# Down projection in one pass over the full output width, with half of the sums accumulated in memory by DMA

## What was changed

The two passes over column halves become one pass over all 2048 columns, in sixteen groups of 1024 rows of the contraction (`hs`), each again in eight steps of two token tiles. A tile now takes four PSUM banks, and 8 blocks of 4 matmuls instead of 16 blocks of 2. VectorE adds the left 1024 columns to the sums in SBUF as before. The right 1024 columns are copied to a staging buffer and stored to the output by a DMA on GpSimd's queue, which for every group but the first adds to what is in memory. Each slice of `intT` is loaded once instead of twice. The activation buffers are guarded by TensorE's count and no longer by VectorE's.

```diff
-    WdV = [R1[:, 0:16384], R1[:, 16384:32768]]
-    ist = [scrv(22528, 4096, BF16), scrv(30720, 4096, BF16)]
-    ps_d = [PS[:, 0:1024], PS[:, 1024:2048]]
+    WdVh = [R1[:, 0:16384], R1[:, 16384:32768]]
+    stgB = [scrv(22528, 1024, F32), scrv(26624, 1024, F32)]
+    ist = [scrv(30720, 2048, BF16), scrv(34816, 2048, BF16)]
+    ps_c = [PS[:, 0:2048], PS[:, 2048:4096]]
...
-    def emit_deq_C(hh, sup):
+    def emit_deq_C(hs):
...
         t_s = em.dma("gpsimd", R4[:],
-                     bass.AP(dsc_d.tensor, sup * 1024 * H + hh * 1024,
-                             [[H, 128], [128 * H, 8], [1, 1024]]),
+                     bass.AP(dsc_d.tensor, hs * 512 * H,
+                             [[H, 128], [128 * H, 4], [1, 2048]]),
                      sem="LDS", wait=[("DV", scl_guard)])
...
-            iw = [("DV", ist_guard[tpp])] if ist_guard[tpp] else []
+        iw = [("PE", ist_guard[tpp])] if ist_guard[tpp] else []
...
+        t_i = em.dma("sync", ist[tpp][:, 0:1024],
+                     bass.AP(intT_h.tensor, (hs * 8) * 128 * T + tp2 * 256,
+                             [[T, 128], [128 * T, 4], [1, 256]]),
+                     sem=isem, wait=iw)
+        t_j = em.dma("gpsimd", ist[tpp][:, 1024:2048],
+                     bass.AP(intT_h.tensor, (hs * 8 + 4) * 128 * T + tp2 * 256,
+                             [[T, 128], [128 * T, 4], [1, 256]]),
+                     sem=jsem, wait=iw)
+        for sub in range(2):
+            tt = tp2 * 2 + sub
+            tpd = tt % 2
+            for i in range(8):
+                for h2 in range(4):
...
+                    em.on("tensor", lambda t, ...: t.matmul(
+                        ps_c[tpd][:, h2 * 512:(h2 + 1) * 512],
+                        ist[tpp][:, i * 256 + sub * 128: i * 256 + sub * 128 + 128],
+                        WdVh[p][:, i * 2048 + h2 * 512: i * 2048 + h2 * 512 + 512],
+                        start=(i == 0), stop=(i == 7)), wait=wt, inc=inc)
...
+            else:
+                t_ev = em.on("vector", lambda v, acc_t=acc_t, tpd=tpd: v.tensor_tensor(
+                    acc_t, acc_t, ps_c[tpd][:, 0:1024], A.add), wait=[("PE", t_mm)], inc=("DV", 1),
+                      tag=f"acc_{hs}_{tt}")
+            wtb2 = [("PE", t_mm)]
+            if stb_guard[tpd]:
+                wtb2.append(("STB0" if tpd == 0 else "STB1", stb_guard[tpd]))
+            t_cpB = em.on("vector", lambda v, tpd=tpd: v.tensor_copy(stgB[tpd], ps_c[tpd][:, 1024:2048]),
+                          wait=wtb2, inc=("DV", 1), tag=f"cpB_{hs}_{tt}")
+            stb_guard[tpd] = em.dma("gpsimd", out_d[tt * 128:(tt + 1) * 128, 1024:2048], stgB[tpd],
+                                    sem="STB0" if tpd == 0 else "STB1", wait=[("DV", t_cpB)],
+                                    **({"accum_op": A.add} if hs > 0 else {}))
+            if hs == 15:
+                em.dma("sync", out_d[tt * 128:(tt + 1) * 128, 0:1024], acc_t,
+                       sem="STO0" if tpd == 0 else "STO1", wait=[("DV", t_ev)])
+            psd_guard[tpd] = t_cpB
+        ist_guard[tpp] = t_mm
```

More of the change, by code:

```diff
@@ L34, in __init__ @@
         self.cnt = {}
-        for s in ("LDC", "LD2", "LDR", "LDX0", "LDX1", "LDW0", "LDW1", "PE", "DV", "AC", "PO", "ST", "STX0", "STX1", "LDB0", "LDB1", "LDS", "STI", "LDI0", "LDI1", "STO0", "STO1", "STF0", "STF1", "LDJ0", "LDJ1"):
+        for s in ("LDC", "LD2", "LDR", "LDX0", "LDX1", "LDW0", "LDW1", "PE", "DV", "AC", "PO", "ST", "STX0", "STX1", "LDB0", "LDB1", "LDS", "STI", "LDI0", "LDI1", "STO0", "STO1", "STF0", "STF1", "LDJ0", "LDJ1", "STB0", "STB1"):
             self.cnt[s] = 0
@@ L864, in build @@
     accF = R2[:].bitcast(F32)
-    WdV = [R1[:, 0:16384], R1[:, 16384:32768]]
-    ist = [scrv(22528, 4096, BF16), scrv(30720, 4096, BF16)]
-    ps_d = [PS[:, 0:1024], PS[:, 1024:2048]]
+    WdVh = [R1[:, 0:16384], R1[:, 16384:32768]]
+    stgB = [scrv(22528, 1024, F32), scrv(26624, 1024, F32)]
+    ist = [scrv(30720, 2048, BF16), scrv(34816, 2048, BF16)]
+    ps_c = [PS[:, 0:2048], PS[:, 2048:4096]]
+    ac_b = bstate["psg"]
+    dv_b = bstate["psu"]
     valset_guard_c = [pe_b, pe_b]
     ist_guard = [0, 0]
-    psd_guard = [0, 0]
-    cstate = {"sto_bar": None}
+    psd_guard = [None, None]
+    stb_guard = [0, 0]
     first_ci = [True, True]
-    def emit_deq_C(hh, sup):
-        nonlocal uglobal, scl_guard
-        p = sup % 2
+    def emit_deq_C(hs):
+        nonlocal scl_guard
+        p = hs % 2
         bsem = "LDB0" if p == 0 else "LDB1"
         t_b = em.dma("sync", R3u8[:, p * 8192:(p + 1) * 8192],
-                     bass.AP(dby_d.tensor, sup * 1024 * H + hh * 1024,
-                             [[H, 128], [128 * H, 8], [1, 1024]]),
+                     bass.AP(dby_d.tensor, hs * 512 * H,
+                             [[H, 128], [128 * H, 4], [1, 2048]]),
                      sem=bsem, wait=[("DV", extr_guard[p])])
         t_s = em.dma("gpsimd", R4[:],
-                     bass.AP(dsc_d.tensor, sup * 1024 * H + hh * 1024,
-                             [[H, 128], [128 * H, 8], [1, 1024]]),
+                     bass.AP(dsc_d.tensor, hs * 512 * H,
+                             [[H, 128], [128 * H, 4], [1, 2048]]),
                      sem="LDS", wait=[("DV", scl_guard)])
@@ L889, in emit_deq_C, with emit_deq_C_pair @@
         return (p, t_b, bsem)
-    def emit_deq_C_pair(hh, sup, gp, dmainfo, tws):
+    def emit_deq_C_pair(hs, gp, dmainfo, tws):
         nonlocal uglobal, scl_guard
         p, t_b, bsem = dmainfo
+        kt = gp
         prs = []
[L895 to L901, removed]
+        for hc in range(2):
+            base = p * 8192 + kt * 2048 + hc * 1024
+            B8 = R3u8[:, base: base + 1024]
+            B32 = R3u8.bitcast(U32)[:, base // 4: base // 4 + 256]
+            sc_sl = R4[:, kt * 2048 + hc * 1024: kt * 2048 + (hc + 1) * 1024]
+            wl = WdVh[p][:, (2 * kt) * 2048 + hc * 1024: (2 * kt) * 2048 + (hc + 1) * 1024]
+            wh = WdVh[p][:, (2 * kt + 1) * 2048 + hc * 1024: (2 * kt + 1) * 2048 + (hc + 1) * 1024]
             prs.append((B8, B32, sc_sl, (wl, wh)))
@@ new lines, in emit_compute_C_tp @@
+    def emit_compute_C_tp(hs, p, t_w, tp2):
+        tpp = tp2 % 2
+        isem = "LDI0" if tpp == 0 else "LDI1"
+        jsem = "LDJ0" if tpp == 0 else "LDJ1"
+        iw = [("PE", ist_guard[tpp])] if ist_guard[tpp] else []
+        if first_ci[tpp]:
+            iw.append(("STI", sti_total))
+            first_ci[tpp] = False
+        t_i = em.dma("sync", ist[tpp][:, 0:1024],
[6 more added lines that the diff above has]
+                     sem=jsem, wait=iw)
+        t_mm = 0
+        for sub in range(2):
[3 more added lines that the diff above has]
+                for h2 in range(4):
+                    wt = []
+                    if i == 0 and h2 == 0:
+                        wt = [(isem, t_i), (jsem, t_j), ("DV", t_w)]
+                        if psd_guard[tpd] is not None:
+                            wt.append(("DV", psd_guard[tpd]))
+                        elif hs == 0:
+                            wt.extend([("AC", ac_b), ("DV", dv_b)])
+                    inc = ("PE", 1) if (i == 7 and h2 == 3) else None
+                    em.on("tensor", lambda t, tpd=tpd, i=i, h2=h2, p=p, tpp=tpp, sub=sub: t.matmul(
+                        ps_c[tpd][:, h2 * 512:(h2 + 1) * 512],
+                        ist[tpp][:, i * 256 + sub * 128: i * 256 + sub * 128 + 128],
+                        WdVh[p][:, i * 2048 + h2 * 512: i * 2048 + h2 * 512 + 512],
+                        start=(i == 0), stop=(i == 7)), wait=wt, inc=inc,
+                          tag=f"dn_{hs}_{tt}_{i}_{h2}")
+            t_mm = em.cnt["PE"]
+            acc_t = accF[:, tt * 1024:(tt + 1) * 1024]
+            if hs == 0:
+                t_ev = em.on("vector", lambda v, acc_t=acc_t, tpd=tpd: v.tensor_copy(
+                    acc_t, ps_c[tpd][:, 0:1024]),
+                             wait=[("PE", t_mm), ("PE", pe_b)], inc=("DV", 1), tag=f"acc0_{tt}")
+            else:
[15 more added lines that the diff above has]
+        ist_guard[tpp] = t_mm
@@ L969, in emit_compute_C_tp @@
         if tp2 == 7:
             valset_guard_c[p] = em.cnt["PE"]
-            if sup == 7:
-                cstate["sto_bar"] = [("STO0", em.cnt["STO0"]), ("STO1", em.cnt["STO1"])]
     cst = []
@@ L976, in build @@
         if s < 16:
-            cst.append([(s // 8, s % 8), emit_deq_C(s // 8, s % 8), [0, 0, 0, 0]])
+            cst.append([s, emit_deq_C(s), [0, 0, 0, 0]])
         for k in range(8):
             if s < 16 and k < 4:
-                emit_deq_C_pair(cst[s][0][0], cst[s][0][1], k, cst[s][1], cst[s][2])
+                emit_deq_C_pair(cst[s][0], k, cst[s][1], cst[s][2])
             if s >= 1:
-                (phh, psup), pdma, ptws = cst[s - 1]
-                emit_compute_C_tp(phh, psup, pdma[0], ptws[3], k)
+                phs, pdma, ptws = cst[s - 1]
+                emit_compute_C_tp(phs, pdma[0], ptws[3], k)
```

(3 more changed lines are left out.)

## The program it belongs to

```python
x = x + attention(layernorm(x))
xt = layernorm(x)                              # 2048 tokens x 2048 per core
Wg, Wu, Wd = dequant(gate), dequant(up), dequant(down)
gate, up = xt @ Wg.T, xt @ Wu.T                # 2048 x 16384
inter = gelu(gate) * up
x = x + inter @ Wd.T                           # down projection, 2048 x 2048
```

## The kernel as it stood

| what | value |
| --- | --- |
| time, median of 2 runs | 11265.14 us |
| the profiled execution, its time | 11264.73 us |
| the profiled execution, span of the slowest core | 11263.2 us |
| spans of the eight cores | 11138.1 to 11263.2 us |
| down projection, first to last matmul | 8274.7 to 11059.1 us |
| in that stretch: TensorE busy | 1980.9 of 2785 us |
| in that stretch: VectorE busy | 1359.2 of 2785 us |
| in that stretch: share of DMA engines, rate | 0.26, 70 GB/s |
| in that stretch: TensorE waiting for VectorE's eviction (L958) | 566.6 us, 48 times |

### Its profile

One profiled execution on the slowest core, in us unless ns is written; L12 is line 12 of the kernel. 1 busy time (PEld: TensorE's weight loads), 2 busy tenths in 40 slices (PEclk: granted clock), 3 DMA queues, 4 the chain that ended last, 5 costly groups with the idle time before them and its releaser, 6 DMA issues.

```text
span 11263.2 us, 104821 instructions; the slowest of 8 cores (11138.1 to 11263.2 us)
## 1 busy us (share of the span) xinstructions
PE 7605.7 (68%) x34159; PEld 3499.1 (31%) x34752; DVE 5793.1 (51%) x10080; ACT 3201.6 (28%) x3044; POOL 215.3 (2%) x230
## 2 busy tenths in 40 slices
PE   4742555555555488887778888888846776667771
PEld 2530222222222133333333333333322332223330
DVE  4147554555434555555555565555355445354531
ACT  1000111111100344444444444444233223232210
POOL 0000000000000000000000000000000000000000
PEclk9975555555577699999999999999978877888885
DMA  2200000000043211221111111111222222322225
GB/s 74 27 12 0 1 1 1 1 1 1 1 92 103 43 38 38 45 44 38 38 38 40 38 38 39 38 38 40 47 53 56 71 68 72 83 61 75 70 67 203
DMA packets 392319, 516.11 MB, mean 46 GB/s; under 512 B 12288, under 2 KB 315648, under 8 KB 381568
## 3 DMA queue, kind: packets, MB, share of 16 engines
q0 software_dynamic: 130848, 189.41, 9.8%
q1 hardware_dynamic: 260960, 319.95, 8.9%
HBM read 514.17 MB, written 117.44 MB: 56 GB/s over the span
## 4 chain that ended last, share of the span: by engine, by line
PE 27%; DVE 23%; ACT 20%; issue 19%; DMA 10%; DVEq 1%; SPq 1%; ACTq 0%; POOL 0%; POOLq 0%
PE PS L941 9%; DMA R<-uby 6%; DVE scr L716 4%; ACT scr L664 4%; PE PS L418 4%; ACT scr L669 4%; PE PS L399 4%; ACT scr L667 4%; ACT scr L665 3%; PE PS L248 3%; DVE stat L469 3%; DVE R L722 3%; ACT scr L661 3%; DVE scr L829 2%; ACT scr L660 2%
## 5 line engine op out<-in xcount | busy, mean ns | idle before, releaser
L813 PE MATMUL PS<-R 128*128 128x512 bf16 x16056 | 3589.5, 384 | 851.6 <-ACT scr L822 722.1
L941 PE MATMUL PS<-R,scr 128*128 128x512 bf16 x8028 | 1981.4, 410 | 931.6 <-DVE R L958 566.6
L813 PEld LDWEIGHTS PS<-R 128*128 128x128 bf16 x16384 | 1616.8, 99 | 2824.0 <-issue 937.0
L707 DVE SCALAR_TENSOR_TENSOR scr<-scr 128x1024 bf16<-128x1024 bf16 x768 | 941.0, 1225 | 1557.7 <-ACT scr L669 795.3
L941 PEld LDWEIGHTS PS<-R,scr 128*128 128x128 bf16 x8192 | 846.3, 104 | 2066.7 <-issue 1353.8
L661 ACT ACTIVATE scr<-scr,consN 128x1024 bf16<-128x1024 uint8 x384 | 437.9, 1140 | 3129.3 <-DVE scr L683 3129.3
L418 PE MATMUL PS<-R,scr 128*128 128x128 bf16 x2176 | 573.0, 264 | 635.4 <-DVE scr L412 556.0
L709 DVE SCALAR_TENSOR_TENSOR scr<-scr,R 128x1024 bf16<-128x1024 bf16 x768 | 935.5, 1218 | 0.0
L716 DVE SCALAR_TENSOR_TENSOR scr<-scr 128x1024 bf16<-128x1024 uint8 x768 | 903.6, 1218 | 0.0
L482 ACT ACTIVATE scr<-PS,stat,consN 128x128 bf16<-128x128 f32 (+15 forms) x256 | 321.8, 1257 | 1682.1 <-DVE stat L388 1556.1
L660 ACT ACTIVATE scr<-scr,consN 128x1024 bf16<-128x1024 uint8 x384 | 473.4, 1233 | 1087.8 <-DVE R L722 1087.8
(11 more groups left out here) (94 smaller groups left out, 4181.3 us busy)
## 6 DMA issues: line engine op xcount, KB each, us to landing
intTh<-scr SPq DMA_DIRECT2D x128, 512.0 KB, 2.7
scr<-intTh SPq DMA_DIRECT2D x128, 512.0 KB, 4.3
scr<-intTh POOLq DMA_DIRECT2D x128, 512.0 KB, 6.2
scr<-x2h SPq DMA_DIRECT2D x32, 1024.0 KB, 5.5
R<-gsc POOLq DMA_DIRECT2D x32, 1024.0 KB, 17.7
R<-usc POOLq DMA_DIRECT2D x32, 1024.0 KB, 24.1
R<-dsc POOLq DMA_DIRECT2D x16, 2048.0 KB, 18.3
scr<-x SPq DMA_DIRECT2D x16, 1024.0 KB, 5.0
```

The lines of the kernel that those rows point to most:

```text
L707: tvals[(uu, "A")] = em.on("vector", lambda vv, tm=tm: vv.scalar_tensor_tensor(tm[1], tm[2], 2.0, tm[1], A.mult, A.add), wait=wtb, inc=("D ...
L813: em.on("tensor", lambda t, pst=pst, tc=tc, lhs=lhs, rhs=rhs, kk=kk: t.matmul(pst[:, tc * 512:(tc + 1) * 512], lhs, rhs, start=(kk == 0), ...
L941: em.on("tensor", lambda t, tpd=tpd, i=i, h2=h2, p=p, tpp=tpp, sub=sub: t.matmul(ps_d[tpd][:, h2 * 512:(h2 + 1) * 512], ist[tpp][:, i * 25 ...
```

## Expected

The prediction took GpSimd's in-order queue in the down projection to decide, with loads waiting behind stores. Terms of 707, 146 and 270 us sum to 1,123 us of added time, giving 12,390 us, range 12,050 to 12,850.

## On the chip

New time over old: 1.105, so slower.

The changed kernel takes 12,581.66 us (median of 11 runs, 12,373.05 to 12,642.17) where the kernel before took 11,375.75 us in 10 runs on the same chips (11,231.5 to 11,595.03). The ratio is 1.105, with a 95% interval of 1.097 to 1.113. I read core 7 of it, where the down projection starts at 8290.0 us, only 27 us later than on the same core before (8262.7).

A forecast was written before the change was run, and what follows sets the result against it.

The forecast's parts named there:

- Steps without a dequantised pair: Down projection, TensorE-paced steps: each gains a chain of add, copy, two issues and landing, 10.4 us times 68, 707 us.
- The scale load: Down projection, group starts: following a group's last store, it delays the first dequantised pair about 18 us, 15 times: 270 us.
- Evictions in steps with a pair: Down projection, VectorE-paced steps: the chain hides, but two more evictions of 1.22 us stay, 60 times 2.4, 146 us.
- The accumulating store: GpSimd's queue in the down projection: size left open, as no row has one; a slow one lengthens every wait behind it.
- What was to be gained: Down projection: half of the activation loads and the barrier between column halves leave, mostly hidden already; no size given.

## Looking back

### Why the prediction was right

The main cause of the loss is the order on GpSimd's queue: the activation load of a step, and the scale load of a group, stand behind a store that waits for the last eviction (a copy or add by which VectorE empties PSUM), so TensorE and VectorE wait for loads that used to be issued a step or two ahead. With the changed kernel's activation and scale loads put ahead again on the same queue, and the stores and copies kept, the kernel took 1.013 of the time before, not 1.105; the down projection went from 3936 us back to 2905 us, with 2777 to 2784 us before.

The prediction named this and gave 12,390 us. The ratio of 1.105 puts the changed kernel at about 12,450 us on the first time of before (1.105 times 11,265), and the measured median was 12,582 us, both in the range of 12,050 to 12,850. Its sum, 1123 us, met 1159 us in the stage on core 7 and 1079 us on core 4, but its terms were off in both directions, and that the misses cancel so nearly is luck:

- **Steps without a dequantised pair**, forecast to grow by 10.4 us each, 707 us in all, for the chain of add, copy, two issues and landing that TensorE waits out: on core 7 they grew by 12.5 us, 849 us in all, on core 4 by 11.5 us, 781 us. The chain was sized well: TensorE stood still for 10.6 us in the mean on core 7 and 11.3 on core 4. What was missed is that TensorE comes back slower. The windows after one of these waits on core 7 (stretch, length, busy us of TensorE, weight loads, VectorE, ScalarE and GpSimd, granted clock, DMA share, GB/s) show it: the first 5 us had a granted clock of 0.50, the lower level of 1.2 GHz, and 13 matmuls; the next 5 us had 0.77 and 20, and the third 0.81:

```profile
9929.00:9934.00 5.00, 5.00 (x13) 1.76 (x12) 0.00 (x0) 0.00 (x0) 0.00 (x0) 0.50 0.00 0
9934.00:9939.00 5.00, 5.00 (x20) 2.02 (x18) 0.00 (x0) 0.00 (x0) 0.00 (x0) 0.77 0.02 3
9939.00:9944.00 5.00, 5.00 (x21) 2.07 (x20) 2.35 (x2) 0.00 (x0) 0.84 (x1) 0.81 0.03 2
```

  On core 4 the start after such a wait is as slow, but then the clock goes to 1.00:

```profile
10095.00:10100.00 5.00, 4.98 (x13) 1.83 (x14) 0.00 (x0) 0.00 (x0) 0.00 (x0) 0.54 0.00 0
10100.00:10105.00 5.00, 5.00 (x25) 2.25 (x23) 0.55 (x1) 0.00 (x0) 0.00 (x0) 1.00 0.01 3
```

  The 64 matmuls of a step take 16.7 us in the mean on core 4 and 18.5 us on core 7, where half of the steps without a pair before, which ran into each other, took 13.8 us (mean 16.4 on core 6). With plain stores, on a core with a granted clock of 0.78 in the stage, they took 16.1 us. So the slow start came with the standstill, and the further 2 us of core 7 went with that core's clock and not with the change.
- **The scale load**, forecast at 18 us for each of 15 groups, 270 us: only 14 of these loads have a store ahead, as the first is issued before the down projection has stored anything. The first pair's step grew by 14.1 us, of which 2.3 us are evictions, so 11.8 us, or 165 us for 14. VectorE did wait for these scales, 227.9 us in the 14 groups, 16.3 us each. But part of that wait replaces shorter ones for ScalarE in the same step, 2.98 and 0.78 us before its first two scalar-tensor operations in a pair whose scales are there, as ScalarE runs on meanwhile.
- **Evictions in steps with a pair**, forecast at 2.4 us each, 146 us: with both loads ahead, 59 such steps grew by 132 us. A tenth less than forecast.
- **The accumulating store**, left open as unpriced: it lands after 5.9 us and holds back the load behind it, which lands after 6.6 us where the forecast had 6.2. With plain stores in place of the accumulating ones the load landed after 4.2 us and the ratio fell to 1.078, so 200 to 300 us of the loss hang on the accumulation, through the order: with the stores left out after the first group, the down projection took 2879 to 2885 us, and with all of them behind the loads 2865 to 2909 us.
- **What was to be gained**, half of the activation loads and no barrier between halves, was called mostly hidden. With both loads ahead the stage was still 121 us longer than before, about what the evictions add, so next to nothing of that gain shows. What can be seen of it is the barrier: before, the one step across it took 36.4 us on core 6 where others of its kind took 27.8.

The Trainium skill, "PSUM — Partial Sum Buffer", section "Engine vs sequencer instructions", says that the queues of ScalarE, VectorE and GpSimdE are strictly first in, first out. The trace agrees: in the changed kernel the load at 9922.11 us starts right behind the store at 9921.57, for which the queue had waited 7.56 us on VectorE's copy, although the load needs nothing of that store. The Trainium skill's "DMA: Bandwidth & Descriptors", section "SWDGE vs HWDGE vs iDMA", adds that accumulation and a cast during a DMA can be issued from GpSimd only. Both the new stores and the scale load (f32 to bf16) are such transfers, so the order on this one queue has to be settled; by that section the plain activation load could also leave it, which no run here tried.

### What to carry to other kernels

Before a store goes on a queue, look at what stands behind it: a store waits for the last result of a step, so every load emitted after it turns from a prefetch into a wait, and if its step has no other work, compute, eviction and load run one after the other. Emit the next step's loads ahead of this step's stores; here that one move was worth 740 to 870 us of 1080 to 1160, depending on the cores compared, and moving the scale load too 157 to 195 us more. Cost the two kinds of step apart: the same chain was hidden in the steps that VectorE set and open in full in those that TensorE set.

### What the hardware showed that was not expected

An accumulating store of 512 KB to memory landed after 5.9 us and a plain one of the same shape after 3.0 us (medians). GpSimd took mostly 0.83 to 0.85 us to issue the first, and 0.53 to 0.77 us for the second. For the same 195.85 MB in the stage, the packets of GpSimd's queue took 28.0% of the 16 engines' span with accumulation and 17.3% without. The added traffic was not felt in the kernel's time: with the loads ahead, the DMA engines were busy 49% of the stage, against 17% without the stores, for 22 us of the stage.

The granted clock after a standstill of 10 to 11 us stood at 0.54 in the first 5 us on core 4 and at 0.50 on core 7 of one execution, and then rose to 1.00 on core 4 and to 0.81 on core 7. The same 64 matmuls took 16.7 us in the mean on the one and 18.5 us on the other, so a step's time read on a single core can be 2 us off.
